# Dummy TensorE products ahead of chosen tasks of an attention and feed-forward kernel

### What does this kernel compute?

```python
def attn(x):                                   # per head h
    q, k, v = (einsum('bsd,hde->bhse', x, W) + b for W, b in (q, k, v))
    scores = einsum('bhse,bhte->bhst', q, k) / sqrt(16)
    p = softmax(where(tril, scores, -inf))
    return einsum('bhst,bhte->bshe', p, v).reshape(B, S, D) @ W_o.T + b_o

def ffn(x):                                    # hidden 768, int32 weights times 1/127
    return (silu(x @ wg.T) * (x @ wu.T)) @ wd.T

x = x + layernorm(attn(layernorm(x)))
return x + layernorm(ffn(layernorm(x)))
```

### What was edited?

A table `FILL` gives a number of dummy products (128x128 by 128x512, bfloat16) for some tasks of the bank ring. A task gets as many as 215 ns products fit into the pause that the plan foresees ahead of it; four entries are set by hand: 8 ahead of the first score product of all, 4 ahead of the first `st` of head group 1 of half 0, 3 ahead of half 1's second `wvt`, 2 ahead of half 1's output product. They are issued after the wait for the task's bank and before its waits for data, and write to the task's own bank, which the task then overwrites. The old dummies stay as they were.

```diff
@@ -452,6 +452,19 @@
 ORDERS, BANK_OF, BANK_BEFORE, PLANNED = plan()
+def fillers():
+
+    durations, end, table = tasks(), 0, {}
+    for task in ORDERS["tensor"]:
+        if task[0] != "warm":
+            idle = PLANNED[task] - durations[task][1] - end
+            if task[0] in RING and end and idle >= 215:
+                table[task] = int(idle / 215)
+        end = PLANNED[task]
+    return {**table, ("max0", 0, 0, 0): 8, ("st", 0, 1, "A", 0): 4, ("wvt", 1, 1): 3, ("attn", 1): 2}
+
+
+FILL = fillers()
@@ -1201,10 +1214,10 @@
-            def keep_busy(products):
+            def keep_busy(products, bank):
 
                 for n in range(products):
-                    nc.tensor.matmul(psum[:, PV_BANK].rearrange("p (a n) -> p a n", n=P), ident_bf[:],
+                    nc.tensor.matmul(bank.rearrange("p (a n) -> p a n", n=P), ident_bf[:],
                                      ident_bf[:].rearrange("p (a n) -> p a n", a=1).broadcast_to([P, BANK // P, P]),
                                      start=True, stop=True)
 
@@ -1259,7 +1272,7 @@
-            keep_busy(WARM_UP)
+            keep_busy(WARM_UP, psum[:, PV_BANK])
@@ -1273,6 +1286,7 @@
                 if kind in RING:
                     bank = open_banks(task)
+                    keep_busy(FILL.get(task, 0), bank[0])
@@ -1282,7 +1296,7 @@
                 elif kind == "warm":
-                    keep_busy(WARM_BETWEEN[a[0]])
+                    keep_busy(WARM_BETWEEN[a[0]], psum[:, PV_BANK])
```

### What does the profiler show before the change?

One profiled execution on the slowest core, in us unless ns is written; L12 is line 12 of the kernel. 1 busy time (PEld: TensorE's weight loads), 2 busy tenths in 40 slices (PEclk: granted clock), 3 DMA queues, 4 the chain that ended last, 5 costly groups with the idle time before them and its releaser, 6 DMA issues. The chain is left out here.

```text
span 124.6 us, 3258 instructions; the slowest of 8 cores (123.3 to 124.6 us)
## 1 busy us (share of the span) xinstructions
PE 109.1 (88%) x1038; PEld 75.7 (61%) x1038; DVE 90.7 (73%) x259; ACT 83.2 (67%) x169; POOL 64.5 (52%) x167
## 2 busy tenths in 40 slices
PE   1998974999985998999899999999999699999930
PEld 0356964697642745657465555545865399999920
DVE  2779796757898399897997986892163579737872
ACT  4056772629992767999999968678698714946500
POOL 7535889789696472652420350182085416470660
PEclk9999999999999599999999999999999999999995
DMA  3981758995546634970000000000000000000022
GB/s 105 194 256 65 211 164 239 224 306 133 150 125 181 168 84 139 210 226 8 6 0 1 5 1 0 6 1 0 8 0 0 0 5 3 0 5 0 3 89 84
DMA packets 9808, 10.61 MB, mean 85 GB/s; under 512 B 1567, under 2 KB 8318, under 8 KB 9790
## 3 DMA queue, kind: packets, MB, share of 16 engines
q1 hardware_dynamic: 9406, 9.59, 28.5%
q0 software_dynamic: 384, 0.79, 2.3%
HBM read 4.99 MB, written 0.52 MB: 44 GB/s over the span
## 5 line engine op out<-in xcount | busy, mean ns | idle before, releaser
L947 DVE CUSTOM_DVE_ANT_0 junk<-psum,mask 128x256 bf16<-128x256 f32 (+1 forms) x64 | 49.5, 816 | 8.8 <-PE psum L1316 7.8
L1114 ACT ACTIVATE probs<-psum 128x512 f32<-128x512 f32 x64 | 34.3, 610 | 7.5 <-PE psum L1336 7.3
L1316 PE MATMUL psum<-k_stack,q_stack 96*128 96x512 bf16 (+1 forms) x96 | 24.6, 354 | 2.9 <-DMA q_stack<-part_q 2.3
L1336 PE MATMUL psum<-q_stack,k_stack 99*128 99x256 bf16 (+3 forms) x192 | 24.1, 254 | 2.2 <-DMA q_stack<-max_t 1.3
L1336 PEld LDWEIGHTS psum<-q_stack,k_stack 99*128 99x128 bf16 x192 | 15.4, 100 | 11.1 <-DVE row_max L947 3.0
L784 POOL TENSOR_TENSOR rstd<-moments,neg_half 128x1 f32<-128x1 f32 (+1 forms) x16 | 9.5, 600 | 16.8 <-DVE moments L883 16.6
L1358 PE MATMUL psum<-probs,v_all 128*32 128x256 f32 (+2 forms) x320 | 16.9, 340 | 0.5 <-POOL probs L848 0.5
L1358 PEld LDWEIGHTS psum<-probs,v_all 128*32 128x32 f32 x320 | 9.2, 109 | 7.2 <-issue 3.3
L832 POOL CAST max_part<-row_max 128x4 bf16<-128x4 f32 (+2 forms) x14 | 2.6, 188 | 20.9 <-DVE row_max L947 20.9
L1316 PEld LDWEIGHTS psum<-k_stack,q_stack 96*128 96x128 bf16 x96 | 7.7, 99 | 9.3 <-DVE row_max L947 2.5
L848 POOL TENSOR_SCALAR_AFFINE_SELECT probs<-probs 128x256 f32<-128x256 f32 x24 | 9.2, 415 | 5.6 <-ACT probs L1114 4.7
(11 more groups left out here) (148 smaller groups left out, 223.0 us busy)
## 6 DMA issues: line engine op xcount, KB each, us to landing
k_stack<-part_k SPq DMA_DIRECT2D x24, 128.0 KB, 2.9
x_in<-in_x_keys SPq DMA_DIRECT2D x4, 256.0 KB, 4.9
q_stack<-part_q POOLq DMA_DIRECT2D x12, 64.0 KB, 3.0
w_int<-in_wg SPq DMA_DIRECT2D x4, 192.0 KB, 4.3
w_int<-in_wu SPq DMA_DIRECT2D x4, 192.0 KB, 4.1
q_stack<-part_q SPq DMA_DIRECT2D x12, 64.0 KB, 2.0
w_int<-in_wd SPq DMA_DIRECT2D x4, 192.0 KB, 3.6
x<-in_x_own SPq DMA_DIRECT2D x2, 256.0 KB, 6.1
```

The source lines that it names most:

```text
L947: nc.vector.tensor_tensor_reduce(out=junk[:, at % 2, 0:n], in0=scores, in1=mask[:, S - n:], scale=1.0, scalar=MASKED, op0=ALU.add, op1=ALU ...
L1114: nc.scalar.activation(prob_unit(X, g, q, hh)[:, 0:columns(X, q)], banks("st", *a)[0][:, 0:columns(X, q)], ACT.Exp, scale=HD ** -0.5)\
L1316: ins = nc.tensor.matmul(bank[half][:, 0:width], q_stack[0:TERM_ROWS, X, h, t * P:(t + 1) * P], k_stack[0:TERM_ROWS, half, h, 0:width], st ...
L1336: ins = nc.tensor.matmul(to[:, at:at + n], k_stack[0:SCORE_ROWS, j // KT, g * GROUP + h, (j % KT) * P:(j % KT + 1) * P], q_stack[0:SCORE_R ...
```

### What were the times without the change?

| what | value |
|---|---|
| time, median of 3 runs | 126.69 us (126.22 to 127.94) |
| profiled execution, its own time | 126.39 us |
| its span, slowest core (all cores) | 124.6 us (123.3 to 124.6) |
| mean granted TensorE clock of the cores | 0.973 to 0.986 |
| TensorE matmul (PE) busy | 109.1 us, 88% |
| VectorE (DVE) busy | 90.7 us, 73% |
| ScalarE (ACT) busy | 83.2 us, 67% |
| GpSimd (POOL) busy | 64.5 us, 52% |

### Faster or slower?

Change in run time: +1.5%.

| what | before | after |
|---|---|---|
| time, median of 5 runs each | 127.61 us | 130.12 us |
| ratio after to before (95% interval) | | 1.0154 (1.0079 to 1.0228) |
| span by core in the profiled execution | 123.3 to 124.6 us | 125.3 to 127.4 us |
| mean granted clock of the cores | 0.973 to 0.986 | 0.989 to 1.000 |

A forecast was written before the change was run, and what follows sets the result against it. The prediction took TensorE to be held by its clock between 37 and 43 us. It summed -0.9 (clock) + 0.4 (output product) + 0.1 (plan's dummies) to about -0.4 us, or 126.3 us, range 125.0 to 127.6.

The forecast's parts named there:

- Where the clock falls: TensorE between 37 and 43 us, mean granted clock 0.75: keeping the clock up there was to gain 0.9 us.
- nothing gained, nothing lost: Ahead of the first scores: eight dummies (1.72 us) fit into a 2.30 us wait where the clock did not fall.
- the 1.30 us wait: TensorE's wait for the shifted maxima: four dummies (0.86 us) fall into it and leave a 0.44 us pause.
- in a pause as well: Ahead of half 1's second `wvt`: the dummies sit in a pause; no separate cost was given.
- The dummies that the plan gave out, 0.1 us: At the plan's own foreseen pauses: dummies delay a score product where the real pause is shorter, costing 0.1 us.
- The two at the output product, 0.4 us: Half 1's output product at 99.54 us, no idle time before it: two dummies push the tail by up to 0.43 us.
- a way to end slower: Dip stays or moves, plan's dummies delay score products; with the output product's 0.43 us, 1.2 us more: 127.9 us.

### Why was the prediction wrong?

The main cause of the slowdown is dummies where TensorE has no pause. The six in the tail (from half 1's output product on), alone, made the kernel 0.98% slower (0.53 to 1.42) and lengthened the end of every core by 1.2 us; those between the first scores and the tail, alone, made it 0.53% slower (0.08 to 0.98) and lengthened that stretch by 1.6 us in the median core. The eight ahead of the first scores, alone, made no difference that can be measured (0.9978, 0.9941 to 1.0014). Together these are 1.3% against 1.5% for the full change. With five of the tail's six taken out of the full change, the kernel was no longer measurably slower than before (1.0013, 0.9970 to 1.0056).

Point by point:

- **Where the clock falls.** The forecast took the half-speed stretch at 40 us from the slowest core's page as the place of the gain, and 0.9 us for it, from the four dummies ahead of the first `st` of head group 1. In the other seven cores the clock fell at 19.5 to 22.3 us. A gain at the clock is there, and may be larger (with the eight dummies ahead of the first scores alone, the clock stayed up there in seven of eight cores, and the stretch from the first scores to the last `wvt` is 1.26 us shorter in the median core), but it comes from the eight dummies, of which the forecast said that nothing is gained by them.
- **The eight ahead of the first scores, "nothing gained, nothing lost".** They do fit into the wait for the transfers to `q_stack`. But they stand ahead of it, and bring a 16 KB instruction fetch (the engines' instructions come in by DMA too) from 21 to 23 us to 17 to 19 us, into the last of these transfers, and the first scores start 0.8 us later. Eight dummies of one column, next to no work, did the same, and two float32 dummies, as long together but half the instructions, did it in only the two of eight cores where the fetch had moved. The net of the eight is then small.
- **The four in "the 1.30 us wait".** That wait for the shifted maxima was the slowest core's. Elsewhere TensorE waited 0.69 us there in one core, 0.15 us in one and at most 0.06 us in five. In one of these five the four delayed the product by 0.6 us, and by 0.9 us against the same core with only the first eight dummies (it starts 0.33 us behind the start of the products ahead of it there, 1.20 us with the full change). The clock had no dip there to be cured.
- **The three ahead of half 1's second `wvt`, "in a pause as well".** Right: in a core compared before and after, TensorE waited 0.91 us there and then 0.17 us behind them.
- **The dummies that the plan gave out, 0.1 us.** This step failed most. The forecast reasoned that the trace shows few waits of TensorE, which is just why a dummy there costs time, and then put next to nothing on it. It did not count how many there are: thirteen between the first scores and the last `wvt`, and four in the tail beside the two at the output product. With the four set by hand and the three in the pause, those in the middle cost 1.6 us, of which the four account for 0.6 to 0.9; the four in the tail cost about 0.8 us (1.2 us for six). So the term was some 1.5 to 1.8 us, an estimate from these numbers. Some stand behind the very wait that they were to fill, as they are issued after the wait for the bank: behind a 0.42 us wait for ScalarE, two of them delay the next score products by 0.44 us. But not every one costs its length: the 20 in the middle last 4.3 us and cost 1.6.
- **The two at the output product, 0.4 us.** Right: no idle time before it, TensorE full behind it, and each dummy in the tail costs nearly its 0.215 us (six cost 1.2 us).

So the sum was -0.9 + 0.4 + 0.1. In its place the traces of the three parts, each alone, give about -0.4 us for the eight (the clock less the late scores), +1.2 for the tail and +1.6 for the middle, or +2.4 us; the full change shows +2.1 us in its trace (the three stretches' medians). The middle's medians are uncertain by some 0.6 us, so the two agree. The forecast named a way to end slower, the plan's dummies delaying score products, and that is part of what happened; with the two at the output product it was priced at 1.2 us more than before, and the whole came to about 2, with the four further dummies of the tail, which it did not name, in it.

Still open: why the time, which is that of the slowest of eight cores, moved less than the median core when the middle's dummies were added, and what else than the fetch can delay the transfers to `q_stack`: in four cores of the kernel with the tail's dummies alone the first scores were 0.6 to 1.1 us late while the fetch had not moved.

### What carries over to other kernels?

Fill a pause only where the trace of every core has one, and behind no wait that it is meant to cover: where the engine has no pause a dummy of 0.215 us costs about that (six cost 1.2 us), whatever a planner foresees. Read the clock by core before the page of the slowest is taken for all. To keep the clock up, take few long products rather than many short ones: two float32 dummies in place of the eight bfloat16 ones, with nothing else of the change, kept the clock up as well, left the instruction fetch where it was in six of eight cores, and made the kernel 1.65% faster than before (0.55 to 2.76%, from three executions).

### What did the hardware show that was not expected?

- Instructions queued ahead of a wait advance the instruction stream, and with it the 16 KB fetch: 16 instructions more moved it from 21.3 to 22.8 us to 17.1 to 18.5 us. One such fetch took 1.0 to 1.7 us. With it among the transfers to `q_stack`, the last of these landed 3.2 to 4.5 us behind the last input transpose in the eight cores, against 2.4 to 2.6 us before.
- With pauses of 2.3 to 2.5 us ahead of the first scores the granted clock fell to 0.5 (1.2 GHz) in seven of eight cores, at the end of the pause or within 1.6 us behind it; with 1.9 us of products at the start of the pause it stayed at 1.0 in seven of eight (bfloat16) and eight of eight (float32). The Trainium skill ("TensorE: Matmul & The Clock Gate", section "What's actually happening") has it that the gate is set by how busy the array has been recently; the one-column dummies, which left the clock to fall, agree with that.
- A dip that is cured in one place can come in another: with the eight dummies alone three cores dipped at 98 to 101 us, where none had before in the profiled execution.
